# First maxima taken per unit, by kind, behind five images' edge filters; paired corner products; moments of images 3 to 7 in the first turn

### Which function is being tuned?

```python
gray = jnp.einsum('bchw,c->bhw', x, w)[:, None]
edges = conv(gray, scharr, padding='SAME')             # two 3x3 filters
edge = jnp.sqrt(jnp.square(edges)).sum(axis=1) / 2
h = jnp.concatenate([edge, txt], axis=1)
xn = layernorm(h)                                      # mean and variance of each row
q, k, v, kp = heads(xn @ W_Q.T), heads(xn @ W_K.T), heads(xn @ W_V.T), heads(xn @ W_K_prime.T)   # 16 heads of 16
out = alpha * softmax(q @ k.T / 4) @ v + (1 - alpha) * softmax(q @ kp.T / 4) @ v
h = h + out @ W_O.T
...
```

### What does the change do?

- The first image's ring goes by units in place of tiles: three matmuls into three neighbouring banks, then one VectorE reduce over all three. Two sets of banks (0 to 2, 4 to 6) alternate. Units are ordered by half of the heads and then by kind, so that the second kind's keys are waited for eight units later.
- Five images' filters, not six, stand ahead of the ring; images 5, 6 and 7 go beside it, seven pieces to an image, and write to banks 3 and 7.
- The corner matrices of the two filters lie on partitions 0 to 5 and 64 to 69, and so do two copies of the side rows: the two corner products go to two row positions of the array, one behind the other. ScalarE issues four side loads an image in place of two.
- Moments of images 3 to 7 move from the stretch around the first ring to units 22 to 26 of the first turn, their square roots (ScalarE) to unit 28 and the reciprocals to unit 30. Image 2 has its own root ahead of the ring.

```diff
     PREPARE = [("inputs", n) for n in range(KC)] + [("project", n) for n in range(3 * KC)]
-    EARLY = 3
-    FIRST = -(-NR // EARLY)
-    TAPS = [(f, kx) for f in range(2) for kx in range(4)]
-    BESIDE = 6
-    def first_ring(r):
-        return range(r * EARLY, min((r + 1) * EARLY, NR))
+    FIRST_RING = [(2 * hh + k, False) for half in range(2) for k in range(KINDS)
+                  for hh in range(half * H0 // 2, (half + 1) * H0 // 2)]
+    FIRST_RING.insert(HALF + 2, (0, True))
+    FIRST_RING.append((1, True))
+    FIRST = len(FIRST_RING)
+    FIRST_BANKS = (0, 4)
+    PIECES = 7
+    CORNERS = PIECES - 1
+    UPPER = 64
+    BESIDE, HELD = 5, 6
+    LATER = 22
+    def first_bank(s):
+        return FIRST_BANKS[s % 2 if s < FIRST - 1 else 0]
+    def first_done(s):
+        return sum(1 if turned else TT for _, turned in FIRST_RING[:s])
     def edge_piece(r):
-        j, n = divmod(r - len(PREPARE), len(TAPS))
-        return (j + BESIDE, n) if 0 <= j < B - BESIDE else (None, None)
+        j, n = divmod(r - len(PREPARE), PIECES + 1)
+        return (j + BESIDE, n) if 0 <= j < B - BESIDE and n < PIECES else (None, None)
     def edges_before(r, back):
         i, n = edge_piece(r - back)
-        return i if n == len(TAPS) - 1 else None
+        return i if n == CORNERS else None
+    def edge_bank(i, f):
+        return 4 + 2 * (i % 2) + f if i < BESIDE else (3, 7)[f]
...
         band = in_prob(2, 3, P).rearrange("p (f k n) -> p f k n", f=2, k=3)
-        corner = in_prob(2, P)[0:6].rearrange("p (f n) -> p f n", f=2)
+        corner = in_prob(P)[0:UPPER + 6]
...
         GW, SW = 2 * (IMG + 2), 2 * IMG
-        grays = [(k1[:, 0:BESIDE * GW], 0), (in_prob(B - BESIDE, GW), BESIDE)]
-        side_rows = [(q1[0:6, 0:BESIDE * SW], 0), (in_prob(B - BESIDE, SW)[0:6], BESIDE)]
+        grays = [(k1[:, 0:HELD * GW], 0), (in_prob(B - HELD, GW), HELD)]
+        side_rows = [(q1[0:UPPER + 6, 0:HELD * SW], 0), (in_prob(B - HELD, SW)[0:UPPER + 6], HELD)]
         def place(areas, i, width):
-            area, first = areas[i >= BESIDE]
+            area, first = areas[i >= HELD]
...
             sp.wait_ge(side_zero.sem, 2)
-            sp.dma_start(corner[0:3, :, P - 1], scharr[:, 0, 2, :].rearrange("f b -> b f"), allow_slow_non_contiguous=True).then_inc(corner_in.sem, 16)
-            sp.dma_start(corner[3:6, :, 0], scharr[:, 0, 0, :].rearrange("f b -> b f"), allow_slow_non_contiguous=True).then_inc(corner_in.sem, 16)
+            for f in range(2):
+                for to, at, ky in ((f * UPPER, P - 1, 2), (f * UPPER + 3, 0, 0)):
+                    sp.dma_start(corner[to:to + 3, at:at + 1], scharr[f, :, ky, :].rearrange("o b -> b o"),
+                                 allow_slow_non_contiguous=True).then_inc(corner_in.sem, 16)
...
             stacks(0, 0, 1)
-            sp.wait_ge(edges_done.sem, edges_done.at(BESIDE, 0))
+            sp.wait_ge(edges_done.sem, edges_done.at(HELD, 0))
...
                     mm.then_inc(ring_full.sem, 1)
+            def first_ring(s):
+                u, turned = FIRST_RING[s]
+                at = first_bank(s)
+                if not turned:
+                    half, n = divmod(FIRST_RING[:s].count((u, turned)) + s - (s > HALF + 2), HALF)
+                    for m in {0: (0, 1), HALF // 2: (2,)}.get(n, ()):
+                        pe.wait_ge(stack_in[half][m].sem, stack_in[half][m].at(0, 16 * len(SLOTS)))
+                if s == 1:
+                    pe.wait_ge(mag_done.sem, mag_done.at(BESIDE, 0))
+                if s >= 2:
+                    pe.wait_ge(ring_free.sem, ring_free.at(0, first_done(s if s == FIRST - 1 else s - 1)))
+                if turned:
+                    pe.transpose(ps[0:2 * NM, at, 0:P], mx[:, u], ident[:]).then_inc(ring_full.sem, 1)
+                else:
+                    for t in range(TT):
+                        mm = pe.matmul(ps[:, at + t, 0:T], qs[0:NS, 0, u // 2, t * P:(t + 1) * P],
+                                       ks[0:NS, 0, u % 2, u // 2], start=True, stop=True)
+                    mm.then_inc(ring_full.sem, TT)
...
             def edges(i, n):
-                u, (f, kx) = i % 2, TAPS[n]
                 gray, side = gray_of(i), side_of(i)
+                out = [ps[:, edge_bank(i, f)].rearrange("p (a c) -> p a c", a=2) for f in range(2)]
                 if n == 0:
                     pe.wait_ge(gray_step.sem, gray_step.at(i, 3))
                     if i >= 2:
-                        pe.wait_ge(mag_done.sem, mag_done.at(i - 1, 0))
-                if i == 0 and kx == 0:
-                    pe.wait_ge(bands_done.sem, 9 * (f + 1))
-                out = ps[:, 4 + 2 * u + f].rearrange("p (a c) -> p a c", a=2)
-                if kx < 3:
-                    mm = pe.matmul(out, band[:, f, kx], gray[:, :, kx:kx + IMG], start=(kx == 0), stop=False)
+                        pe.wait_ge(mag_done.sem, mag_done.at(i - 1 if i < BESIDE else i, 0))
+                    if i == BESIDE:
+                        pe.wait_ge(rest_done.sem, rest_done.at(1, 3 * KC))
+                if n < CORNERS:
+                    f, kx = divmod(n, 3)
+                    if i == 0 and kx == 0:
+                        pe.wait_ge(bands_done.sem, 9 * (f + 1))
+                    pe.matmul(out[f], band[:, f, kx], gray[:, :, kx:kx + IMG], start=(kx == 0), stop=False)
                 else:
-                    if f == 0:
-                        pe.wait_ge(side_in[i].sem, 32)
-                    mm = pe.matmul(out, corner[:, f], side, start=False, stop=True)
-                if n == len(TAPS) - 1:
+                    pe.wait_ge(side_in[i].sem, 64)
+                    for f in range(2):
+                        rows = slice(f * UPPER, f * UPPER + 6)
+                        mm = pe.matmul(out[f], corner[rows], side[rows], start=False, stop=True, tile_position=(f * UPPER, 0))
...
                 mm.then_inc(wTd.sem, 1)
-            pe.wait_ge(corner_in.sem, 32)
-            for n in range(len(TAPS)):
+            pe.wait_ge(corner_in.sem, 64)
+            for n in range(PIECES):
...
                 turn_weight(n)
-            for n in range(len(TAPS)):
+            for n in range(PIECES):
...
             for i in range(2, BESIDE):
-                for n in range(len(TAPS)):
+                for n in range(PIECES):
...
             for r in range(FIRST):
-                ring(0, 0, first_ring(r))
+                first_ring(r)
...
                                        ).then_inc(exp_done.sem, 1)
+                    if not prev and v == LATER + B - 2:
+                        roots(3, B)
...
                 for f in range(2):
-                    act.activation(mag[:, u, f].rearrange("p a c -> p (a c)"), ps[:, 4 + 2 * u + f], ACT.Abs,
+                    act.activation(mag[:, u, f].rearrange("p a c -> p (a c)"), ps[:, edge_bank(i, f)], ACT.Abs,
...
                     shifted = bass.AP(row.tensor, row.offset, [list(row.ap[0]), [1, 3], [1, IMG]])
-                    act.dma_start(side[3 * (1 - a):3 * (2 - a), 1 - a], shifted).then_inc(side_in[i].sem, 16)
+                    for f in range(2):
+                        to = f * UPPER + 3 * (1 - a)
+                        act.dma_start(side[to:to + 3, 1 - a], shifted).then_inc(side_in[i].sem, 16)
...
                 magnitudes(i)
+                if i == 3:
+                    roots(2, 3)
...
                     magnitudes(i)
-                if edges_before(r, 4) == B - 1:
-                    roots(2, B)
...
                         dve.sem_inc(ring_free.sem, 1)
+            def first_ring(s):
+                u, turned = FIRST_RING[s]
+                bank = first_bank(s)
+                dve.wait_ge(ring_full.sem, ring_full.at(0, first_done(s + 1)))
+                if not turned:
+                    hh = u // 2
+                    at = mx_of[:, hh // (H0 // 2), u % 2, hh % (H0 // 2)]
+                    dve.tensor_reduce(at, ps[:, bank:bank + TT, 0:T], AX.X, ALU.max).then_inc(ring_free.sem, TT)
+                else:
+                    dve.tensor_scalar(mneg[0:NM, u, 0], ps[0:NM, bank, 0:P], -1.0, None, ALU.mult).then_inc(mneg_step.sem, 1)
+                    dve.wait_ge(mneg_step.sem, mneg_step.at(0, u + 1))
+                    dve.scalar_tensor_tensor(mneg[0:NM, u, 1], ps[0:NM, bank, 0:P], -1.0, mneg[0:NM, u, 0],
+                                             ALU.mult, ALU.subtract).then_inc(mneg_done.sem, 1)
+                    dve.wait_ge(mneg_done.sem, mneg_done.at(0, u + 1))
+                    dve.sem_inc(ring_free.sem, 1)
...
                             new_moments(i + of)
+                    if not prev and LATER <= v < LATER + B - 3:
+                        moments(v - LATER + 3)
+                    if not prev and v == LATER + B:
+                        inverses(3, 3, B)
...
                 edge_rows(i)
-                moments(i)
+                if i == 2:
+                    moments(i)
             dve.wait_ge(borders.sem, 4)
```

(12 more changed lines are left out.)

### Where does the old version spend its time?

The page is one execution under the profiler, slowest core; times in us unless marked ns, Lnnn a source line. Parts: engine busy times, 40 slices in busy tenths (PEclk is TensorE's granted clock), DMA queues, the critical chain, the costliest instruction groups (busy, mean ns, idle before and its releaser), DMA issues.

```text
span 1815.7 us, 29086 instructions
## 1 busy us (share of the span) xinstructions
PE 1747.6 (96%) x9935; PEld 1115.4 (61%) x9935; DVE 1005.1 (55%) x2073; ACT 677.3 (37%) x1290; POOL 409.7 (23%) x415
## 2 busy tenths in 40 slices
PE   7989999899999998999999999999999999999997
PEld 3324444344444435777755666666767679999997
DVE  6597877778788898888865444443211112222221
ACT  2106656566666686545532322233010111111110
POOL 2101120110201003898722221110211211000000
PEclk9988999999999999999999999999999999999999
DMA  6832632426324402000074000000000003423211
GB/s 190 138 66 41 119 78 43 82 45 114 74 47 87 82 2 74 1 0 0 1 294 110 0 0 0 1 1 1 34 28 20 32 20 111 175 104 107 102 32 34
DMA packets 111955, 112.84 MB, mean 62 GB/s; under 512 B 11455, under 2 KB 104433, under 8 KB 111858
## 3 DMA queue, kind: packets, MB, share of 16 engines
q1 hardware_dynamic: 98610, 83.21, 20.3%
q10 hardware_dynamic: 9600, 18.92, 2.9%
q0 software_dynamic: 3648, 9.46, 1.4%
HBM read 78.51 MB, written 32.93 MB: 61 GB/s over the span
## 4 chain that ended last, share of the span: by engine, by line
PE 88%; DVE 7%; issue 2%; ACT 2%; DMA 0%; DVEq 0%; POOL 0%; ACTq 0%; POOLq 0%
PE ps_e L2218 11%; PE ps_e L2151 9%; PE ps_a L614 8%; PE ps_a L588 7%; PE ps_m L1651 6%; PE ps_a L603 6%; PE ps_e L2227 5%; PE ps_m L1794 5%; PE ps_e L2160 5%; PE ps_m L1722 4%; PE ps_m L1752 4%; PE ps_a L559 4%; PE ps_m L1667 3%; DVE mx L961 3%; PE ps_a L688 2%
## 5 line engine op out<-in xcount | busy, mean ns | idle before, releaser
L961 DVE TENSOR_REDUCE mx<-ps_a 128x1 f32<-128x384 f32 x768 | 379.7, 550 | 52.2 <-PE ps_a L588 50.4
L820 ACT ACTIVATE prob<-ps_a 128x768 f32<-128x768 f32 (+1 forms) x512 | 305.7, 650 | 96.7 <-PE ps_a L603 95.7
L588 PE MATMUL ps_a<-w,qs 96*128 96x384 bf16 x768 | 242.1, 338 | 7.7 <-DVE mx L961 3.8
L603 PE MATMUL ps_a<-qs,w 100*128 100x384 bf16 x768 | 207.1, 331 | 5.5 <-issue 4.0
L2218 PEld LDWEIGHTS ps_e<-xTr,w 128*128 128x128 f32 x1792 | 206.0, 193 | 2.2 <-issue 0.8
L2218 PE MATMUL ps_e<-xTr,w 128*128 128x128 f32 x1792 | 206.3, 276 | 0.6 <-DVE xTr L2394 0.6
L588 PEld LDWEIGHTS ps_a<-w,qs 96*128 96x128 bf16 x768 | 72.9, 98 | 182.2 <-DVE mx L961 103.6
L614 PE MATMUL ps_a<-prob,vp 128*32 128x384 f32 x1536 | 163.3, 498 | 0.0
L2151 PE MATMUL ps_e<-xT_all,w 128*128 x448 | 145.7, 486 | 0.0
L2283 ACT ACTIVATE gel_r<-ps_e 128x512 f32<-128x512 f32 x56 | 33.4, 597 | 280.9 <-PE ps_e L2218 280.9
L1651 PE MATMUL ps_m<-w 128*128 128x352 f32 x384 | 122.3, 462 | 2.2 <-ACT w L1828 1.2
(11 more groups left out here) (266 smaller groups left out, 2585.1 us busy)
## 6 DMA issues: line engine op xcount, KB each, us to landing
w<-parts_dram SPq DMA_DIRECT2D x192, 96.0 KB, 5.2
w<-in_L_ffn_W_dram ACTq DMA_DIRECT2D x18, 1024.0 KB, 8.3
parts_dram<-w SPq DMA_DIRECT2D x24, 576.0 KB, 3.4
qs<-parts_dram SPq DMA_DIRECT2D x96, 96.0 KB, 4.0
prob<-in_x_dram SPq DMA_DIRECT2D x24, 256.0 KB, 3.6
w<-in_L_ffn_W_dram SPq DMA_DIRECT2D x6, 1024.0 KB, 12.8
grouped_x<-empty_row SPq DMA_DIRECT2D x1, 4352.0 KB, 24.3
grouped_h<-empty_row SPq DMA_DIRECT2D x1, 4240.5 KB, 33.9
```

What stands on the lines that cost most here:

```text
L588: mm = pe.matmul(ps[:, r % 3, 0:T], qs[0:NS, b, u // 2, t * P:(t + 1) * P], ks[0:NS, b, u % 2, u // 2], start=True, stop=True)
L603: mm = pe.matmul(ps[:, scores_at(v, more) + t, 0:T], ks[0:NS + 4, b, kp, hh, t * P:(t + 1) * P], qs[0:NS + 4, b, hh], start=True, stop=True)
L820: act.activation(prob[:, g % 2, j, ts.start:ts.stop], ps[:, at + ts.start:at + ts.stop, 0:T], ACT.Exp).then_inc(exp_done.sem, 1)
L961: dve.tensor_reduce(at, ps[:, r % 3, 0:T], AX.X, ALU.max).then_inc(ring_free.sem, 1)
```

### How fast was the old version?

| | |
|---|---|
| device time, median of 3 runs | 1818.8 us (1815.71 to 1819.44) |
| the profiled execution's own time | 1817.46 us |
| its span in the profile | 1815.7 us |
| busy share of the span: TensorE (PE) | 96% |
| VectorE (DVE) | 55% |
| ScalarE (ACT) | 37% |
| GpSimd (POOL) | 23% |
| chain that ended last: PE / DVE / issue / ACT | 88% / 7% / 2% / 2% |

### What was predicted before the run?

TensorE was taken to bound nearly everywhere, with TensorE and VectorE alternating at the first image's ring. Earlier first scores (-16.5), moments and roots (+7.5) and clock (-1) sum to -10 us: 1809 us, range 1801 to 1815.

### Faster or slower?

The edit hardly moved the run time (-0.4%).

The changed kernel takes 1809.95 us (median of 6 runs, 1808.73 to 1812.23) against 1818.95 us before (6 runs, 1815.71 to 1820.77). The ratio is 0.996 with a 95% interval of 0.9948 to 0.9972, so 5.1 to 9.5 us of 1819 are gained; the medians are 9.0 us apart. The profiled execution took 1810.65 us, its span is 1808.9 us.

What follows compares the result with a forecast made beforehand.

Steps and rivals of the forecast that it cites:

- step on three images in place of four: Ahead of the first image's row maxima: three images' filters, not four, stand there, saving 10.7 us.
- The length of the maxima: First image's row maxima, start to first scores: about 56 us, against 61.9 before.
- The merged reduce: VectorE at the first image's row maxima: one reduce over three tiles takes about 1.3 us, against 1.45 for three.
- the start of the maxima: First image's row maxima begin at 65.5 us, against 76.20 before; first scores at 121.5, 16.5 us earlier.
- charged this to the stacks alone: Ahead of the maxima: doubled side loads hold ScalarE 0.69 us each, delaying the first image's stacks by 2 to 4 us.
- The next three images' filters: TensorE ahead of the maxima: with corner products side by side an image takes about 6.6 us, against 7.6.
- the forecast of 1 us an image: Paired corner products on TensorE: an image's filters take about 6.6 us side by side, against 7.6.
- The part given back: First turn: moments and square roots moved there cost 7.5 us; a steadier TensorE clock returns 1 us.
- 5 us for the moments in the first turn: VectorE, first turn: five images' moments, 1.3 us each, where it was busy 9.18 of 10 us, delay about 5 us.
- 2.5 for the roots: ScalarE, first turn: square roots force two table loads of 1.28 us, delaying scores about 2.5 us more.
- 1 us of clock the other way: Around the first scores: a steadier TensorE may keep its clock, gaining 1 us.
- The strongest way to the other side: Before the maxima: late stacks make TensorE wait some 12 us and halve its clock; ends near 1823 us; slower 0.05.

### Why the prediction's total held, and which of its steps failed

**Main cause: image 5's filters moved to where TensorE has room.** The kernel gained 9.0 us by the medians (1818.95 to 1809.95). Ahead of the first image's row maxima an image's filters cost TensorE their whole time, 7.6 us with the two corner products one after the other; beside the maxima, which VectorE's reduces pace, they cost little: with one image more the maxima took 63.5 us in place of 61.9. In the kernel before, this one move alone made it 5.0 us faster (1812.79 against 1817.83, ratio 0.9978, 0.9965 to 0.9991), and the changed kernel with six images ahead again kept only 2.2 us of the gain by the medians (ratio 0.9990, 0.9979 to 1.0002). The first maxima took 54.6 us with two images beside them and 54.5 with three. The prediction had this in its step on three images in place of four, and it held: with the move alone the maxima began 7.5 us earlier.

**The length of the maxima was right.** 56 us were forecast and 54.5 measured, for 61.9 before. Of the 7.4 us, removing the moments gave most: with them back the maxima took 59.0 us, 4.5 longer. The merged reduce was sized well (1.3 forecast, 1.28 measured, 1.40 for three), but it gives only 1.2 us of the whole stretch, as the kernel with three reduces a unit shows.

**The step that failed is the start of the maxima.** It was forecast at 65.5 us and came at 73.1; the first scores were forecast 16.5 us earlier and came 10.55 earlier. The prediction saw that ScalarE is held 0.69 us by each of the doubled side loads, but charged this to the stacks alone, at 2 to 4 us, and its sum left even that out: 65.5 is the 76.20 of before less the 10.7 saved on filters. In the trace the loads stood in line ahead of other work of ScalarE that TensorE waited for. The filters of image 2 began 1.54 us later than before. The next three images' filters, forecast at 19.8 us, took 25.8: 4.02 us were a wait for ScalarE's magnitudes, which free the filters' banks, and 2.6 us were clock. In the stretch from 60 to 70 us, with that wait in it, the granted clock was 0.66 (between the levels of 1.2 and 2.4 GHz), and image 4's twelve filter instructions took 8.02 us where 5.42 are usual at the full clock. An earlier wait, 4.19 us for ScalarE's copies of the turned weights, cost less than its length, since TensorE had come to it sooner: the filters behind it began 0.72 us later than before. Two runs show that the loads are the cause. With serial corner products and two loads an image the maxima began at 67.4 us, although each image's filters take 0.85 us longer so. With the four loads issued by SyncE both waits were gone, the maxima began at 62.4 us and the kernel took 1802.30 us. The Trainium skill says in "DMA: Bandwidth & Descriptors", section "Issuing engines are not separate DMA queues", that issuing from several engines saves only the sequencer's issue time, which is usually small relative to the DMA. Here that time, 0.67 us a load on ScalarE, stood ahead of work that TensorE needed, and moving the loads off ScalarE was worth 7.65 us by the medians.

**The paired corner products work and yet earned nothing as built.** Two took 1.13 us together and 1.98 one after the other, so the forecast of 1 us an image (0.85 measured) was near. The Trainium skill's "TensorE: Matmul & The Clock Gate", part 3, describes matmuls on different row groups of the array running at the same time, and the trace agrees. But their doubled loads cost as much: with serial corners and two loads an image the kernel took 1809.13 us against 1809.95.

**The part given back was right as a sum.** 5 us for the moments in the first turn (the first image's second scores, exponentials and products), 2.5 for the roots and 1 us of clock the other way were forecast, 6.5 together. From the first scores to the second turn the kernel took 5.6 us more than before, and with moments and roots put back 0.5 us more. VectorE was busy 9.25 to 9.73 of 10 us in those units and TensorE fell to 7.7 to 7.8. The three terms were not tested apart: in the trace TensorE waited there 2.9 us for VectorE's reduces and once 1.36 us for the exponentials behind the roots. What the moments cost the turn they had saved at the maxima, so that their move lost about 0.5 us in the trace, and the medians (1.0 us apart) can't tell it from nothing. The Trainium skill's "ScalarE: Activation LUTs" gives in "What ACT_TABLE_LOAD costs" 1283 ns for a load and 1380 ns for a drain; the trace shows 1.28 us for each of the two loads, but the root began 0.01 us behind the first and the second began 0.02 us behind the root, so no such drain stands between them here.

**The total held better than its steps, and in part by luck.** Up to the second turn the forecast was 10 us and the profiles show 4.96. The profiles part by 1.8 us more behind it, in instructions that the change leaves alone, and the medians by 9.0 in all. So about 2 to 4 us of the agreement are not explained by the forecast's reasons, and remain open. The clock may have a share in it: 34 further executions of the kernel before took 1821.4 to 1822.0 us at a mean granted clock of 0.985 and 1814.1 to 1817.4 at 0.989, and the changed kernel's were granted 0.990 to 0.993; no run tells how large the share is. Of three profiles with the same TensorE instructions up to there, the maxima began at 70.06 and 70.27 us in two and at 73.06 in the changed kernel's, which had a granted clock of 0.83 in place of 1.00 from 30 to 40 us.

The strongest way to the other side, a wait of some 12 us for the stacks, did not come: TensorE waited for ScalarE, not for them. Where ScalarE was freed, the stacks' loads stopped TensorE for 0.87 us at 62.4 us.

### What carries over to other kernels?

Work that costs the busiest engine its full time in a stretch of its own can be free beside a stretch that another engine paces; look at the length of that stretch with and without it (here 54.5 us with three images beside it and 54.6 with two). Before more DMAs are issued, look at what else the issuing engine does for the critical engine in that stretch: a load of 3 KB held ScalarE 0.67 us, while SyncE issued the same loads and neither long wait for ScalarE was left on TensorE. A move pays only if the place it goes to has room on the same engine: VectorE, busy 9.2 of 10 us in the first turn, had none, and what the moments saved at the maxima (4.5 us) was lost again behind them.

### What was not expected of the hardware?

Four side loads on ScalarE took 2.78 us to issue (0.7 each) from 39.42 us on, but 5.87 us from 45.24 us on, when SyncE was issuing stores of the parts; why was not tried. And kernels with the same TensorE instructions up to the ring reached it 3 us apart, with different granted clocks: the 24 projection instructions took 8.01 us at a granted clock of 1.00 (30 to 40 us) and 9.70 at 0.83, after the same wait of 1.1 us.
